# Layer norm of the first 512 tokens moved across a stage boundary, in a loop of six attention and feed-forward layers

**Profiler page.** The page is one execution under the profiler, slowest core; times in us unless marked ns, Lnnn a source line. Parts: engine busy times, 40 slices in busy tenths (PEclk is TensorE's granted clock), DMA queues, the critical chain, the costliest instruction groups (busy, mean ns, idle before and its releaser), DMA issues. The chain is left out here.

```text
span 4798.3 us, 84181 instructions
## 1 busy us (share of the span) xinstructions
PE 3762.5 (78%) x30634; PEld 2806.8 (58%) x30634; DVE 2935.1 (61%) x5649; ACT 2469.7 (51%) x5087; POOL 1783.5 (37%) x1358
## 2 busy tenths in 40 slices
PE   7553679846235659988998899988998899889987
PEld 3221269823002247766776677766776677667765
DVE  3545347645887657645765576656664676457755
ACT  1253336635233446645665566555664566556654
POOL 0000020032001157722774077506771477227740
PEclk8686679968557879989999999999998999899999
DMA  2000016510000021111111111011111111111111
GB/s 78 20 0 8 15 49 212 186 39 18 0 12 1 1 84 37 29 33 32 37 31 33 30 37 35 19 45 31 37 26 41 26 36 29 33 32 37 33 31 62
DMA packets 74402, 189.01 MB, mean 39 GB/s; under 512 B 12586, under 2 KB 32645, under 8 KB 68997
## 3 DMA queue, kind: packets, MB, share of 16 engines
q1 hardware_dynamic: 70917, 175.13, 12.8%
q0 software_dynamic: 3072, 8.39, 0.5%
HBM read 113.50 MB, written 20.45 MB: 28 GB/s over the span
## 5 line engine op out<-in xcount | busy, mean ns | idle before, releaser
L2154 PE MATMUL la_proj_ps<-layer_wa,la_xs 128*128 128x512 f32 x3456 | 954.7, 412 | 104.2 <-DVE la_xs L2366 98.7
L2154 PEld LDWEIGHTS la_proj_ps<-layer_wa,la_xs 128*128 128x128 f32 x3456 | 615.2, 191 | 220.9 <-DVE la_xs L2366 103.9
L2347 POOL TENSOR_TENSOR la_rot<-la_rot,la_rb 128x512 f32<-128x512 f32 x384 | 495.7, 1291 | 559.2 <-DVE la_rb L2386 559.2
L2350 POOL TENSOR_TENSOR la_rn<-la_norm,la_minus_half 128x8 f32<-128x8 f32 x384 | 645.4, 1681 | 0.0
L2310 ACT ACTIVATE la_pr<-la_s_ps,la_nb 128x128 f32<-128x128 f32 x1536 | 439.3, 368 | 302.4 <-DVE la_nb L2399 302.4
L2399 DVE TENSOR_REDUCE la_nb<-la_s_ps 128x4 f32<-128x512 f32 x384 | 265.6, 692 | 486.8 <-PE la_s_ps L2199 484.9
L2529 PE MATMUL lf_gu<-lf_xh,layer_wf 128*128 128x512 f32 x1056 | 378.2, 419 | 46.8 <-DVE lf_xl L2649 46.8
L2355 POOL TENSOR_TENSOR la_rot<-la_rot,la_rn 128x512 f32<-128x512 f32 x384 | 401.0, 1044 | 30.1
L2267 ACT ACTIVATE la_sq<-la_proj_ps 128x512 f32<-128x512 f32 x384 | 229.7, 598 | 223.3 <-PE la_proj_ps L2154 219.8
L2248 PE MATMUL la_t_ps<-la_oT,layer_wa 128*128 128x256 f32 x2304 | 309.3, 293 | 8.5 <-DVE la_oT L2419 8.5
L2248 PEld LDWEIGHTS la_t_ps<-la_oT,layer_wa 128*128 128x128 f32 x2304 | 292.9, 199 | 10.2 <-DVE la_oT L2419 10.2
(11 more groups left out here) (465 smaller groups left out, 8390.7 us busy)
## 6 DMA issues: line engine op xcount, KB each, us to landing
la_vm<-la_vt SPq DMA_DIRECT2D x186, 260.0 KB, 2.9
moe_raw<-in_moe_w SPq DMA_DIRECT2D x24, 1536.0 KB, 6.8
lf_raw<-in_l_wqkv SPq DMA_DIRECT2D x72, 256.0 KB, 2.7
la_raw<-in_l_w SPq DMA_DIRECT2D x54, 256.0 KB, 2.7
layer_tabs<-in_rotary SPq DMA_DIRECT2D x7, 1024.0 KB, 4.8
lf_raw<-in_l_wo SPq DMA_DIRECT2D x24, 256.0 KB, 2.8
sorted_x<-zeros SPq DMA_DIRECT2D x1, 5888.0 KB, 20.0
mb_xb<-sorted_x SPq DMA_DIRECT2D x23, 256.0 KB, 7.0
```

The source lines that it names most:

```text
L2154: last = nc.tensor.matmul(proj_ps[:, n % 2], xs[p][:, t % 2, c, :], W.wq(q, c, first, 512), start=(c == 0 and k == 0), stop=(c == C - 1 an ...
L2347: nc.gpsimd.tensor_tensor(part, part, rb[:, j % 2], ALU.add).then_inc(sum_ok, 1)
L2350: nc.gpsimd.tensor_tensor(dst, norm2[:, t % 2, j, :], minus_half[:, :], ALU.pow).then_inc(pow_ok, 1)
```

**Timings so far.**

- time, median of 3: 4802.77 us (4801.35 to 4807.12)
- profiled execution: its own time, its span: 4800.38 us, 4798.3 us
- TensorE matmul busy: 3762.5 us (78%)
- VectorE, ScalarE, GpSimd busy: 2935.1 us (61%), 2469.7 us (51%), 1783.5 us (37%)
- mean granted TensorE clock: 0.882
- one layer, first norm matmul to first norm matmul of the next: about 509 us (2104.5, then 2613.6)

**Task.**

```python
def shift_tokens(t):
    a, s = jnp.split(t, 2, -1)
    s = jnp.pad(s, ((0, 0), (1, 0), (0, 0)))[:, :-1]
    return jnp.concatenate([a, s], -1)

def attn_layer(x, Wqkv, qs, ksc, Wo):
    qkv = x @ Wqkv
    q, k, v = jnp.split(qkv, 3, -1)
    ...
    q = l2norm(q) * qs
    k = l2norm(k) * ksc
    ...
    out = local_attention(q, k, v)      # 16 heads of 64, window 64
    return out @ Wo

def ffn_layer(x, g, bln, W1, b1, W2, b2):
    mu = x.mean(-1, keepdims=True)
    var = ((x - mu) ** 2).mean(-1, keepdims=True)
    xn = (x - mu) / jnp.sqrt(var + 1e-05) * g + bln
    hg = xn @ W1 + b1
    a, gate = jnp.split(hg, 2, -1)
    return a * jax.nn.gelu(gate, approximate=False) @ W2 + b2

for i in range(DEPTH):                  # 6
    x = attn_layer(shift_tokens(x), Wqkv[i], q_scale[i], k_scale[i], Wo[i]) + x
    x = ffn_layer(shift_tokens(x), ln_g[i], ln_b[i], W1[i], b1[i], W2[i], b2[i]) + x
```

**Modification.**

- The norm of group 0 is computed inside the attention's last tile, from tokens whose attention output has been added: GpSimd's sum follows the last key of the rotary work, the mean and variance matmuls use the projection's PSUM banks, VectorE's and ScalarE's parts stand between the last tile's steps (`steps` and `last_steps`). Its result lies in columns of the attention's weights that are used no more. The feed-forward's first chunk reads it there.
- The two parts of the attention's first tile are made in the feed-forward's last chunks (or, for the first layer, in the block that loads the first weights).
- Each stage's semaphores are allocated once, outside the loop, and SyncE clears them at the start of the other stage; the two clearing blocks in the loop are gone. The loop is made with `hint_back_edge=True`.

```diff
+class Seam:
+    def __init__(self, W, sb):
+        self.xs = [sb(f"xs{n}", [P, 2, C, P], F32R) for n in range(2)]
+        self.sq = sb("sq", [P, 2, G])
+        self.rb = sb("rb", [P, 2, G])
+        self.rot = sb("rot", [P, 2, INNER])
+        self.xsum, self.sqsum = self.rb[:, 0], self.rb[:, 1]
+        self.xn = self.rot[:, 0].rearrange("p (c n) -> p c n", c=C)
+        self.xh, self.xl = [wa[:, WQKV - C * G:WQKV].rearrange("p (c n) -> p c n", c=C) for wa in W.wa]
...
+def tile_high(nc, M, Z, t):
+    for c in range(C):
+        last = nc.scalar.activation(M.xs[0][:, t % 2, c, :], tile_tokens(Z, c, t, P, c), ACT.Copy)
+    return last
+
+def tile_low(nc, M, Z, t):
+    for c in range(C):
+        last = nc.vector.tensor_tensor(M.xs[1][:, t % 2, c, :], tile_tokens(Z, c, t, P, c),
+                                       M.xs[0][:, t % 2, c, :].bitcast(F32), ALU.subtract)
+    return last
...
-        with nc.Fori(0, DEPTH) as layer:
-            local_attention(nc, K, Z, A, W, layer, "la")
-            layer_ffn(nc, K, Z, A, W, layer, "lf")
+        with nc.Fori(0, DEPTH, hint_back_edge=True) as layer:
+            local_attention(nc, K, Z, A, W, M, layer, "la", la_sems, lf_sems)
+            layer_ffn(nc, K, Z, A, W, M, layer, "lf", lf_sems, la_sems)
...
 # local_attention, order of the steps
                     ("exp", t, 2), ("nrm", t, 1), ("evict", n, 0)]
+            seq += [("n_sum", t, 0), ("n_mean", t, 0), ("n_centre", t, 0)] * last
             seq += [("Y", p, 0), ("yadd", p, 0)] if y else [("J", n, 5), ("v", n, 1)]
             seq += [("xh", n + 1, 0), ("xl", n + 1, 0), ("PT", t, 2), ("copy", t, 2), ("J", n, 3)]
+            seq += [("n_square", t, 0)] * last
             seq += [("S", t, 3), ("sq", n, 3), ("max", t, 3), ("PV", t, 2), ("T", n, 1)]
...
             seq += [("yadd", p, 1)] * y
+            seq += [("n_sqsum", t, 0)] * last
             seq += [("OT", t, 0), ("oh", t, 0), ("low", t, 0), ("PT", t, 3), ("copy", t, 3), ("J", n + 1, 0)]
+            seq += [("n_var", t, 0)] * last
             return seq
-        order = [x for t in range(-2, NA + 1) for x in steps(t) if 0 <= x[1] < NA]
+        def last_steps(t):
+            return [("PV", t, 3), ("nrm", t, 3), ("OT", t, 1), ("oh", t, 1), ("n_rstd", t, 0), ("low", t, 1),
+                    ("Y", t, 0), ("n_scale", t, 0), ("yadd", t, 0), ("Y", t, 1), ("n_xh", t, 0), ("n_xl", t, 0),
+                    ("yadd", t, 1)]
+        order = [x for t in range(-2, NA) for x in steps(t) if 0 <= x[1] < NA and x != ("xh", 0, 0) and
+                 x != ("xl", 0, 0)] + last_steps(NA - 1)
...
             def _(sp):
+                for sem in other_sems:
+                    sp.sem_clear(sem)
                 sp.dma_start(W.vec[:, :], layer_rows(A["l_vec"], layer)).then_inc(vec_ok, 16)
...
+                def n_rstd(t, _):
+                    act.wait_ge(n_var_ok, 1)
+                    act.wait_ge(low, NWF)
+                    nc.scalar.activation(raw[:, 0], proj_ps[:, 1], ACT.Ln, bias=K.eps[:, 0:1]).then_inc(n_lnv_ok, 1)
+                    act.wait_ge(n_lnv_ok, 1)
+                    nc.scalar.activation(raw[:, 0], raw[:, 0], ACT.Exp, scale=-0.5).then_inc(n_rstd_ok, 1)
...
+                pool.wait_ge(dve_took, by_dve["Y", TG - 1, 1])
+                nc.gpsimd.tensor_tensor(M.xsum, group_tokens(Z, 0, 0), group_tokens(Z, 1, 0, 1), ALU.add
+                                        ).then_inc(n_xsum_ok, 1)
...
 # layer_ffn
+                for sem in other_sems:
+                    sp.sem_clear(sem)
                 fetch_tables(sp, W, A, layer + 1, tabled)
...
-                    if i == 0:
-                        pe.wait_ge(xl_ready, g + 1)
+                    if i == 0 and g:
+                        pe.wait_ge(xl_ready, g)
...
-                            x = (xh[:, g % 2, c], xl[:, g % 2, c])
+                            x = (xh[:, g % 2, c], xl[:, g % 2, c]) if g else (M.xh[:, c], M.xl[:, c])
...
-                mean(0)
-                var(0)
...
-                square(0)
-                inverse_std(0)
-                x_high(0)
...
+                    if k == N - 4:
+                        act.wait_ge(added, 1)
+                        tile_high(nc, M, Z, 0).then_inc(tile_ready, 1)
...
-                centre(0)
-                sum_squares(0)
-                scale(0)
-                x_low(0)
...
+                    if k == N - 3:
+                        dve.wait_ge(tile_ready, 1)
+                        tile_low(nc, M, Z, 0)
```

More of the change, by code:

```diff
@@ L1979, in take_low, with tile_tokens, group_tokens @@
     return nc.vector.tensor_tensor(w[1][:, part], raw, w[0][:, part].bitcast(F32), ALU.subtract)
+LA_SIGNALS = ("xh", "xl", "proj", "sq", "rot", "v", "ssq", "norm", "pow", "rsum",
+              "mul", "scores", "maxed", "exped", "turned", "copied", "pv", "out", "turn",
+              "t_act", "t_dve", "nrm", "out_high", "set", "own", "loaded", "vec", "high", "low", "halo",
+              "up", "down", "n_xsum", "n_mean", "n_centred", "n_squares", "n_sqsum", "n_var", "n_lnv",
+              "n_rstd", "n_scaled", "n_xn", "n_xh")
+LF_SIGNALS = ("xsum", "mean", "centred", "squares", "sqsum", "var", "lnv", "rstd",
+              "scaled", "xn", "xh", "xl", "gu", "gelu", "prod", "high", "low", "down", "added",
+              "tabled", "loaded", "w_high", "w_low", "tab_scaled", "tile_high")
+class Seam:
[7 more added lines that the diff above has]
+        self.xh, self.xl = [wa[:, WQKV - C * G:WQKV].rearrange("p (c n) -> p c n", c=C) for wa in W.wa]
+def tile_tokens(Z, c, t, n, shift=0):
+    first = (t // NT) * SP1 + (t % NT) * P + 1 - shift
+    return Z[:, c, first:first + n]
+def tile_high(nc, M, Z, t):
[7 more added lines that the diff above has]
+    return last
+def group_tokens(Z, c, g, shift=0):
+    first = (g // GB) * SP1 + 1 + (g % GB) * G - shift
+    return Z[:, c, first:first + G]
 def transformer(nc, K, Z, A):
@@ L1985, in transformer @@
         W = LayerBuffers(lambda n, sh, dt=F32: s.enter_context(nc.sbuf_tensor(f"layer_{n}", sh, dt)))
+        M = Seam(W, lambda n, sh, dt=F32: s.enter_context(nc.sbuf_tensor(f"seam_{n}", sh, dt)))
+        sems = lambda stage, names: [s.enter_context(nc.semaphore(f"{stage}_{n}")) for n in names]
+        la_sems, lf_sems = sems("la", LA_SIGNALS), sems("lf", LF_SIGNALS)
         with nc.sbuf_tensor("first_raw", [P, NWA, PIECE_COLS], F32) as raw, \
                 nc.sbuf_tensor("first_mask", [P, 2, P], F32) as mask, \
-                semaphores(nc, "first", "tabled", "mask", "loaded", "high", "low", "scaled") as (
-                    tabled, masked, loaded, high, low, scaled), nc.Block(no_gpsimd_drain=True) as block:
+                semaphores(nc, "first", "tabled", "mask", "loaded", "high", "low", "scaled", "x_high") as (
+                    tabled, masked, loaded, high, low, scaled, x_high), nc.Block(no_gpsimd_drain=True) as block:
             @block.sync
@@ L2008, in _ @@
             def _(act):
+                tile_high(nc, M, Z, 0).then_inc(x_high, 1)
                 for n in range(NWA):
@@ L2014, in _ @@
             def _(dve):
+                dve.wait_ge(x_high, 1)
+                tile_low(nc, M, Z, 0)
                 for n in range(NWA):
@@ L2021, in _, with local_attention @@
                     nc.vector.tensor_copy(W.mask16[:, :, i], mask[:, :, :])
-        with nc.Fori(0, DEPTH) as layer:
-            local_attention(nc, K, Z, A, W, layer, "la")
-            layer_ffn(nc, K, Z, A, W, layer, "lf")
-def local_attention(nc, K, Z, A, W, layer, tag):
+        with nc.Fori(0, DEPTH, hint_back_edge=True) as layer:
+            local_attention(nc, K, Z, A, W, M, layer, "la", la_sems, lf_sems)
+            layer_ffn(nc, K, Z, A, W, M, layer, "lf", lf_sems, la_sems)
+        with nc.Block(no_gpsimd_drain=True) as block:
+            @block.sync
+            def _(sp):
+                for sem in lf_sems:
+                    sp.sem_clear(sem)
+def local_attention(nc, K, Z, A, W, M, layer, tag, sems, other_sems):
     NA = B * NT
@@ L2033, in local_attention @@
         sb = lambda n, sh, dt=F32: s.enter_context(nc.sbuf_tensor(f"{tag}_{n}", sh, dt))
[L2034 to L2037, removed]
+        xs, sq, rb, rot = M.xs, M.sq, M.rb, M.rot
         ssq = sb("ssq", [P, 2, 4, 8, 2])
@@ L2065, in steps @@
                 seq += [("wh", t, 0), ("wl", t, 0)]
+            last = t == NA - 1
             seq += [("halo", t, 1), ("evict", t, 2), ("PT", t, 0), ("copy", t, 0), ("J", n, 1)]
@@ L2093, in follow @@
                     do[name](t, i)
[L2095 to L2102, removed]
+        ztok = lambda c, t, n: tile_tokens(Z, c, t, n)
+        (xh_ok, xl_ok, proj_ok, sq_ok, rot_ok, v_ok, ssq_ok, norm_ok, pow_ok, sum_ok,
                 mul_ok, scores_ok, max_ok, exp_ok, turned_ok, copy_ok, pv_ok, out_ok, turn_ok,
                 act_took, dve_took, nrm_ok, high_ok, set_ok, dve_own, loaded, vec_ok, high, low, halo_ok,
-                up_ok, down_ok), \
```

(142 more changed lines are left out.)

**Effect.** Faster: a run takes 3.3% less time than it did.

The changed kernel took 4639.57 us (median of 4, 4628.1 to 4649.8) beside 4802.5 us before (median of now four runs): a ratio of 0.9669, interval 0.9644 to 0.9693, or 163 us less. The profiled execution has a span of 4630.3 us against 4798.3.

The account below looks back on a forecast made before the run. The prediction took the kernel, where the change acts, as bound by TensorE standing still. Gains of 96 us at the attention/feed-forward boundary, 22 at back edges and about 1 at entry took 4802.8 to about 4684 us, range 4655 to 4718.

Parts of the forecast that it names:

- What the boundary itself costs: Between attention's last sum and feed-forward's first instruction: 2.67 us with two block ends, an estimated 1.3 to 2.67 with one.
- The slip of the last tile: Attention's last tile: inserted norm steps stand between links of its chain, delaying it an estimated 1 to 3 us.
- The gap at the boundary: Between attention's last projection and first feed-forward matmul: 19.61 us shrink to about 3 to 6, gaining 13.5 to 16.9.
- The clock at the boundary: Between attention and feed-forward: TensorE stops for less time and keeps its clock, a us more per layer.
- The back edge: Loop's jump to the next layer: TensorE starts 2 to 6.6 us sooner, taken as 4.5 x 5 = 22 us.
- The strongest way to the other side: Attention's last tile: norm's work comes back whole, clears cost an estimated 1.5 us a layer more; 4812 us, slower 0.02.

**Why the direction was right and the size too small.**

The main cause of the gain is the norm of the first 512 tokens, which no longer stands between attention and feed-forward. TensorE's gap there fell from 19.6 to 2.5 us in the second layer, and with the norm alone put back it was 18.3 us again and the layers took 117.1 us more, of 161.6 us gained in them.

The forecast was 119 us less: 96 at the boundary of attention and feed-forward (16 a layer: about 15 from the gap and 1 from TensorE's clock), 22 at the five jumps back (4.5 each) and 1 at the entry. The mechanism was the forecast's. What failed is the size of two terms, both on the careful side: the price of starting again behind a stage, taken as half to all of the wait seen before, and the clock, taken as 1 us a layer and as nothing behind the jump.

- **What the boundary itself costs.** The forecast took 1.3 to 2.67 us for the restart, half to all of the 2.67 us between the last sum and the first instruction of the feed-forward. It is 0.40 us. With the clearing blocks alone put back the two gaps grew by 2.84 us for 43 semaphores and by 1.68 us for 25, so the clears, one after another on SyncE, were nearly the whole boundary. In the kernel before 32 and 24 were cleared: by these prices an estimated 2.1 and 1.6 us, and GpSimd's first instruction did come 2.28 and 1.60 us sooner after the change. Halving a wait between "two blocks" was no measurement: the number of semaphores in them was the size.
- **The slip of the last tile.** Estimated at 1 to 3 us because the inserted steps delay the tile's chain. They do not: the same steps up to the last projection took 18.83 us before and 18.91 with the norm's steps among them, for VectorE and ScalarE had been idle more than half of the attention's last 26.3 us. What did slip is the norm's own end: where the last projection ran at full clock (6.02 us instead of 7.51), VectorE ended 2.13 us behind it. So this term was right in size, by another way than the one given. In two of the six layers the projection was slow again (7.50 us) and the gap 1.05 us, with the same end of the stage: there VectorE's chain sets the end, so the projection's clock gave nothing further.
- **The gap at the boundary.** Added up as they stand, slip and restart give a gap of 2.3 to 5.7 us, and the 2.53 us measured in the second layer lie inside; the forecast rounded them to 3 to 6 and took the middle. Over six layers the gap gave 106.2 us instead of 90.
- **The clock at the boundary.** One us a layer was forecast. From the first projection to the first feed-forward matmul the second layer went from 391.4 to 371.4 us, 20.0 us less: 17.1 from the gap, 1.5 from the last projection and the rest from the work ahead of it, mostly the first projections. Over six layers the last two are 16.9 us instead of 6.
- **The back edge.** Forecast were 2 to 6.6 us a jump, taken as 4.5, with "how fast the loop jump itself is" left open. The gap fell by 9.34 - 2.49 = 6.85 us, above even the upper bound, and over five jumps by 34.1 us instead of 22. All three parts were in the chain: without the hint alone the gap was 5.4 to 5.7 us, with the first tile's parts alone put back 4.75 us, with the clearing blocks alone 4.17 us.
- **The clock behind the back edge.** This was not in the sum at all: the first projections of the next layer went from 9.18 us at a granted clock of 0.84 to 7.91 us at 1.00. Together with these 1.27 us, which lie inside the 20.0 above, the change at this back edge is worth about 8.1 us where the forecast had 4.5. It did not come at every jump: behind the last of the five the first 24 matmuls took 8.8 us again, at a granted clock of 0.83, where they took 7.5 behind the others.

So 106.2 + 16.9 + 34.1 us stand where the forecast had 118, and a further 4.4 us lie in the feed-forwards, which no term named: 161.6 in all. About 4.7 us of it come from two layers that, in the profile before, took 2.3 to 2.4 us longer than the second up to the first feed-forward matmul. The time ahead of the layers moved by 11 us between the two profiles and ranged from 1715.4 to 1742.4 us over all; no run isolated why, and neither this nor the 4.6 us behind the layers is claimed for the change.

The strongest way to the other side, that the norm's 17.9 us of work come back whole in the last tile, is refuted by the same 18.83 and 18.91 us: no more than the 2.13 us behind the projection came back.

**What to carry to other kernels.**

A serial chain at a stage's start is worth nearly its full length on the engine that waits (here 17.1 of 19.6 us), if the stage before has idle time on the same engines: add up that idle time in its last window first, and then check which engine ends last, since that one sets the new boundary. To see whether the moved work costs anything there, compare from the same step to the same step, not stretches of the same length. Price the boundary itself by what is in it (clears, jump, first loads), not by a share of the wait. And an idle stretch of the matmul engine can cost twice, once as the gap and again as slow work behind it: here 6.85 us and 1.27 us at one jump, though the second part did not follow every gap.

**What the runs showed of the hardware.**

- A semaphore clear on SyncE costs 66 to 67 ns in a clearing block, one after another (2.84 us for 43, 1.68 us for 25). At the head of the other stage 43 clears put SyncE's first transfer 2.33 us behind GpSimd's first instruction (an estimated 54 ns each); in the changed kernel TensorE waited for none of it, but with the norm put back GpSimd's later work met VectorE's scaling, which took 4.78 us instead of 2.88. A block's end by itself is short: TensorE started 0.40 us behind VectorE's last instruction.
- The jump back of the hardware loop without its hint kept VectorE, ScalarE and TensorE 3.1 to 3.3 us longer than GpSimd (second layer; 2.4 to 3.6 over the five jumps), with "issue" as what ended the wait; with the hint these four started within 0.5 us of each other. The Trainium skill, Advanced Engine Details and Errata, section Control Flow Timing, gives about 108 ns for a compare-and-branch; the 3.1 us here are far more, so by the measurement a branch's price alone does not cover a loop's back edge.
- TensorE's granted clock is one of two levels (1.2 and 2.4 GHz; 0.50 over the first two us of the feed-forward after, 1.00 over the projections before it): after the idle 9.34 us the mean was 0.84 over the first projections, after 2.49 us it was 1.00. The Trainium skill, TensorE: Matmul & The Clock Gate, section "What's actually happening", says that the throttled state is the default and activity releases it; the trace agrees here. It is no fixed price for a gap, though: with the norm put back the first projections took 8.82 us at 0.81 behind a gap of 2.49 us, and in the changed kernel itself the 2.53 us in front of the second layer's feed-forward were followed by 0.50 while the 2.49 us at its back edge were followed by 1.00. No run here tells why.
